# Attention: the order of the product with V and the product with ones on TensorE

**Profile.** One profiled execution on the slowest core, in us unless ns is written; L12 is line 12 of the kernel. 1 busy time (PEld: TensorE's weight loads), 2 busy tenths in 40 slices (PEclk: granted clock), 3 DMA queues, 4 the chain that ended last, 5 costly groups with the idle time before them and its releaser, 6 DMA issues. The chain is left out here.

```text
span 2805.7 us, 40298 instructions
## 1 busy us (share of the span) xinstructions
PE 2390.0 (85%) x14872; PEld 1638.0 (58%) x14872; DVE 1521.0 (54%) x2191; ACT 973.5 (35%) x1825; POOL 1045.2 (37%) x804
## 2 busy tenths in 40 slices
PE   2984879998879999745799999999995899958899
PEld 2873734443844444311677777877783667646676
DVE  4442457775456776215354444444546787557764
ACT  1320025555005555100344444544533541045400
POOL 2220056672054674100133322322333556435664
PEclk9996969999969999878899999999997999979999
DMA  6654811010920010459433344244313441044410
GB/s 190 205 196 123 212 39 46 36 47 20 248 82 35 35 46 24 146 164 326 165 135 106 117 139 139 90 139 139 124 45 108 151 149 36 17 118 147 142 38 13
DMA packets 145960, 314.08 MB, mean 112 GB/s; under 512 B 24426, under 2 KB 40554, under 8 KB 137578
## 3 DMA queue, kind: packets, MB, share of 16 engines
q1 hardware_dynamic: 115338, 260.48, 29.3%
q10 hardware_dynamic: 28160, 43.00, 5.0%
q0 software_dynamic: 2304, 8.39, 0.8%
HBM read 218.85 MB, written 76.19 MB: 105 GB/s over the span
## 5 line engine op out<-in xcount | busy, mean ns | idle before, releaser
L815 DVE TENSOR_REDUCE at_nm<-at_ps_a 128x1 f32<-128x512 f32 x512 | 326.4, 679 | 190.0 <-PE at_ps_a L668 190.0
L1230 DVE TENSOR_TENSOR ml_f_low<-ml_f,ml_f_high 128x512 fp32r<-128x512 f32 x128 | 177.0, 1383 | 388.2 <-ACT ml_f_high L1205 388.2
L1279 POOL TENSOR_TENSOR ml_ht_low<-ml_hf,ml_ht_high 128x512 fp32r<-128x512 f32 x128 | 166.0, 1297 | 543.1 <-ACT ml_hf L1202 543.1
L759 ACT ACTIVATE at_pt<-at_ps_c 128x512 f32<-128x512 f32 x512 | 278.0, 595 | 229.2 <-PE at_ps_c L685 229.2
L1403 POOL TENSOR_TENSOR sb_tmp<-sb_coef,sb_wx 128x312 f32<-128x312 f32 x206 | 184.0, 930 | 116.5 <-DMA sb_coef<-tab_sphere 88.3
L1403 POOL TENSOR_TENSOR sa_tmp<-sa_coef,sa_wx 128x312 f32<-128x312 f32 x206 | 184.2, 930 | 115.2 <-DMA sa_coef<-tab_sphere 86.1
L1201 ACT ACTIVATE ml_ht_high<-ml_ps_h,ml_b1t 128x512 fp32r<-128x512 f32 x128 | 88.1, 689 | 375.9 <-PE ml_ps_h L1140 341.9
L1151 PE MATMUL ml_ps_o<-ml_f_high,ml_ht_high 128*128 128x512 f32 x512 | 201.1, 393 | 19.7 <-POOL ml_ht_low L1279 10.7
L1140 PE MATMUL ml_ps_h<-ml_xt_high,ml_f_high 128*128 128x512 f32 x512 | 205.2, 401 | 10.7 <-issue 7.2
L509 PE MATMUL cv_ps_pc<-at_taps,cv_z 128*128 128x96 f32 x1248 | 154.7, 284 | 64.0 <-DMA cv_z<-z_scratch 63.6
L1515 PE MATMUL sb_ps_z<-sb_xn_high,sb_m_high 128*104 128x512 f32 x412 | 166.6, 404 | 41.2 <-DVE sb_m_low L1418 41.2
(11 more groups left out here) (186 smaller groups left out, 5454.9 us busy)
## 6 DMA issues: line engine op xcount, KB each, us to landing
ml_f<-in_L_conv_fc_weight SPq DMA_DIRECT2D x64, 1024.0 KB, 4.8
cv_z<-z_scratch SPq DMA_DIRECT2D x104, 384.0 KB, 7.6
z_scratch<-pj_z SPq DMA_DIRECT2D x64, 384.0 KB, 2.3
at_ts<-at_q SPq DMA_DIRECT2D x64, 256.0 KB, 2.5
sa_xw<-x SPq DMA_DIRECT2D x40, 256.0 KB, 4.3
sb_xw<-x SPq DMA_DIRECT2D x40, 256.0 KB, 4.5
pj_x<-in_x SPq DMA_DIRECT2D x4, 2048.0 KB, 15.8
attended<-at_osb SPq DMA_DIRECT2D x32, 256.0 KB, 2.0
```

What stands on the lines that cost most here:

```text
L759: nc.scalar.activation(pt[:, t, h], ps_c[:, e % RING], ACT.Exp).then_inc(emptied, 1)
L815: nc.vector.tensor_reduce(nm[:, g % 2, h, t:t + 1], ps_a[:, e % RING], AX_X, ALU.max, negate=True).then_inc(maxed, 1)
L1230: nc.vector.tensor_tensor(f2p[1][:, s % 2], f2[:, s // CH % 2, s % CH], f2p[0][:, s % 2].bitcast(F32), ALU.subtract).then_inc(f2_low, 1)
L1279: nc.gpsimd.tensor_tensor(hT[1][:, s % 2], hf[:, s % 2], hT[0][:, s % 2].bitcast(F32), ALU.subtract).then_inc(h_low, 1)
```

**Starting point.**

- time before, median of 3 runs: 2808.96 us (2808.49 to 2817.55)
- the profiled execution's own time: 2807.41 us
- its span: 2805.7 us
- its mean granted TensorE clock: 0.930
- TensorE busy, whole span: 2390.0 us (85%)
- VectorE busy: 1521.0 us (54%)
- ScalarE busy: 973.5 us (35%)
- score matmuls (L668), first and last start: 360.0 us, 1104.1 us

**Computes.**

```python
qk = jnp.einsum('bceqd,bcekd->bceqk', q.astype(jnp.float32), k.astype(jnp.float32)) / math.sqrt(h)
a = jax.nn.softmax(qk, axis=-1)
o = jnp.einsum('bceqk,bcekd->bceqd', a, v.astype(jnp.float32))
```

**Patch.**

`values` and `sums` of a key tile were issued in alternate steps, `values` when m = n - 3 is even and `sums` when it is odd. Now both are issued, one right after the other, in the step in which m is odd, and nothing of the two in the step in which m is even. m odd means n even, and the two transposing steps (n mod 8 equal to 4 and 6) are even too. ScalarE's copy of the finished `ps_o` moves one step later, to stand right before the copy of `ps_r`.

```diff
                 m = n - AV_LAG
-                if m >= 0:
-                    (sums if m % 2 else values)(m // PER_G, m // 2 % WT)
+                if m >= 0 and m % 2:
+                    values(m // PER_G, m // 2 % WT)
+                    sums(m // PER_G, m // 2 % WT)
                 if n % PER_G == V_AT and n // PER_G + 1 < NG:
...
             for n in range(-LEAD, STEPS + AV_LAG + 1):
                 m = n - AV_LAG - 1
-                if m >= 0 and m % PER_G == PER_G - 2:
+                if m >= 0 and m % PER_G == PER_G - 1:
                     copy_products(m // PER_G)
-                if m >= 0 and m % PER_G == PER_G - 1:
                     copy_sums(m // PER_G)
```

**Outcome.** Run time went up by 3.4%.

| | before | after |
|---|---|---|
| time, median of 4 runs each | 2810.72 us | 2906.15 us (2900.5 to 2909.68) |
| ratio, 95% interval | | 1.0335 (1.0312 to 1.0357) |
| the profiled execution's own time, its span | 2807.41, 2805.7 us | 2909.68, 2908.0 us |
| mean granted TensorE clock | 0.930 | 0.927 |
| TensorE busy, whole span | 2390.0 us | 2394.5 us |

The change costs 95 us, and TensorE's busy time is what it was: the loss is idle time. It lies in the attention. From the first score matmul to the end of the last product, the first call took 334.1 us before (360.0 to 694.1) and 381.5 after (358.0 to 739.5), the second 334.0 (799.7 to 1133.7) and 383.5 (848.5 to 1232.0): 96.9 us more together.

What follows compares the result with a forecast made beforehand. TensorE was taken to bound the attention; 128 pairs of steps, each 0.66 to 0.78 us longer, add 84 to 100 us, taken as 86, giving 2895 us, range 2868 to 2915.

Steps and rivals of the forecast that it cites:

- What bounds: Inside the attention: TensorE is the bound, busy 248.2 of 250 us; a product covers the ring's wait within 2.14 us.
- Which of the two waits: At the ring of three buffers: the first exponential ends last, near 1.84 us, the first maximum near 1.65.
- The short step: Step without a product: matmuls end at 1.14 us, TensorE then stands until the exponential releases it, near 1.92 us.
- The long step: Step with both products: 2.14 us plus a second product of 0.88 to 1.00 us.
- The sum: Attention's pairs of steps: 4.94 to 5.06 us instead of 4.28; over 128 pairs 84 to 100 us more.
- The step that failed: Choice within 84 to 100 us: a lower clock makes the stall smaller, so the lower end, 86 us.
- The way to the other side: Short steps: the ring's wait does not bind, only 0.12 us a pair is saved, 2794 us; chance of faster 0.04.

**Why the prediction was right, and where a step of it missed.**

The main cause of the slowdown (2810.72 to 2906.15 us): TensorE's order of work now leaves every second step without a product, and in such a step it stands still for 0.82 us until ScalarE's first exponential returns a PSUM buffer. The trace before had 5.1 us of such waits, most of them in the first steps of a call, which had no product there either; the trace after has 98.3 us in 120 of them. With a fourth buffer for the key tiles alone the time fell to 2846.62 us; with maxima over half the scores as well it was 2808.55 us, and the same kernel with the products taking turns again took 2803.38 us, so these reliefs are worth some 98 us in the new order and about 5 in the old. Some 8 of the 98 us are not the change's loss given back: the last steps of the calls became shorter than before the change. In the regular groups of eight steps 0.57 of the added 2.80 us stay, beside 0.27 us of waiting in each of the four steps without a product, and no run separates them further.

Point by point:

- **What bounds.** The forecast was that TensorE is the bound and that the products hide a wait which ends near 1.9 us, below the 2.14 us of a step. The runs bear it out: a step without a product took 2.00 us where TensorE's own work in it ends near 1.14.
- **Which of the two waits.** The exponential was forecast to end last, the maximum before it. A group of eight steps took 18.74 us before the change and 21.54 after. Taking the maximum over half the scores left it at 21.54 us; a fourth key buffer took it to 20.38. Right, though the trace's weight loads name the maximum.
- **The short step was mis-sized by 0.08 us.** It was put at 1.92 us and measured 2.00. The end of the first exponential was read as half of a row of two, 1.29 + 0.55 = 1.84 us; but two that follow each other overlap, one alone lasts 0.595 us on average, and with its start at 1.28 it ends at 1.88. To the next step it was another 0.12 us, not 0.08.
- **The long step** was put at 3.02 to 3.14 us and measured 3.02: the distance between two products of the same kind, 0.89 us, was the one read from a product and the transposition behind it. Its saving of some 0.1 us on the turn between kinds is real and far too small.
- **The sum.** Pairs were to become 0.66 to 0.78 us longer, 84 to 100 us in all. A group of four pairs grew by 2.80 us, 0.70 a pair, or 90 us over 128 pairs; the two calls grew by 96.9 us, the timed kernel by 95.4.
- **The step that failed** is the choice within this range: "where the clock is lower TensorE's own part is longer and the stall smaller, so I take the lower end, 86 us". The low clock of the second call, 0.91 in the mean of 800 to 1050 us before the change, lies in the lead-in, the eleven steps with maxima alone (0.50 from 800 to 830 us), and the first steps behind it, not in its regular steps: there it is 1.00 before and after. And in the last steps of a call the clock fell after the change. Those steps have no scores, and from the last transposition of the maxima to the end they took 28.8 and 30.3 us, against 23.0 and 22.7: 13 of the 96.9 us. So the forecast, 2895, was 11 us short of the 2906.15 measured.
- **The way to the other side** was that the wait would not bind, and 2794 us. It did bind, by the 98.3 us above.

The rows on the clock, kernel before: the lead-in and a regular stretch of the second call, and the last steps of the first (columns: span, busy time of PE, PEld, DVE, ACT, POOL, granted clock, DMA share, GB/s),

```profile
800.00:830.00 30.00, 23.70 (x146) 13.45 (x146) 14.56 (x24) 1.75 (x3) 29.45 (x13) 0.50 0.14 53
860.00:1050.00 190.00, 188.64 (x2151) 82.21 (x2144) 138.95 (x204) 109.96 (x204) 130.63 (x60) 1.00 0.12 43
672.00:694.00 22.00, 22.00 (x176) 8.73 (x168) 3.37 (x2) 11.93 (x22) 1.29 (x1) 1.00 0.07 25
```

and the same for the kernel after, with the last steps of the second call besides:

```profile
920.00:1160.00 240.00, 203.69 (x2389) 97.60 (x2391) 154.10 (x223) 121.54 (x223) 145.61 (x68) 1.00 0.10 38
...
722.00:736.00 14.00, 12.51 (x74) 4.29 (x76) 3.36 (x2) 4.58 (x10) 1.27 (x1) 0.76 0.05 20
...
1204.00:1226.00 22.00, 19.19 (x112) 7.10 (x116) 3.37 (x2) 9.15 (x17) 1.27 (x1) 0.77 0.04 13
```

The Trainium skill's page "Perfetto Trace Analysis" (Optimization Strategy) says that the same gap, repeated on the engine that ought to be saturated, can mean that SBUF or PSUM has no room for the next tile. The trace agrees: the gap is 0.75 to 0.84 us in all 120 cases, and with a fourth buffer no wait for the exponential is left there, only one of 0.54 us for the maximum.

**What to carry to other kernels.**

When work of the bounding engine is grouped, count each step that it leaves: in a ring of buffers every step needs enough work of its own to cover the way of a tile through the other engines (here 2.00 us from a step's start to its first buffer back), and an average over two steps does not help. Where the ring can't grow, spread the independent work evenly, as the order before the change did. To tell which of two waits ends last, do not rest on one row (here the matmul's named it, the weight load's did not), but shorten one of the two: only the one that ends last moves the time, and behind it stands the next.

**What the runs showed of the hardware beyond the expected.**

The granted clock fell in the last steps of both calls after the change, to 0.76 and 0.77 in the mean, where it had been 1.00 before with TensorE busy all through. Two of the products there, kernel after:

```profile
724.66 1.94 PE L709 MATMUL at_ps_o<-at_pt,at_v 128*32 128x512 f32 x8
726.37 1.77 PE L717 MATMUL at_ps_r<-at_pt,at_ones 128*32 128x512 f32 x8
```

A product takes 1.94 us instead of 1.06 here, near the lower of the clock's two levels, 1.2 GHz (the granted clock is 0.52 in the mean from 724.6 to 728.0 us); what TensorE did before was short groups of matmuls with idle gaps of 0.75 us. The Trainium skill's page "TensorE: Matmul & The Clock Gate" (A second HAM failure mode: psum-queue depth-cycling) tells of a kernel whose short idle times between groups, as it cycles through PSUM, make the clock swing between its levels. The last steps here agree with it (0.76 and 0.77), the regular ones do not (1.00 with a gap of 0.82 us every 5 us). The cost is small: with the maxima over half the scores the last steps of the second call, with the same gaps of 0.75 us, kept a clock of 1.00 and the quick products and took 25.5 us, so of the 28.8 and 30.3 us some 3 and 5 us are the clock's, as an estimate from these three numbers. What makes these stretches differ was not tried.

A second product of the same tiling follows the first after 0.89 us, while the turn from a product to the next score matmuls takes 0.97 to 1.00 us. Pairing does save that 0.1 us, once in two steps, but the stall that it opens is eight times as long.

Pairing gains more where the stall is away. With a fourth key buffer and the maxima over half the scores, in the last steps of a call, four key matmuls of two steps ran side by side in 0.52 us, where two alone took as long; the stretch from the last transposition to the end took 18.9 us, and 23.2 us in the same kernel with the products taking turns.
